# An index bound, without an error, on the row gathers of two graph-attention layers

## The diff under test

Every row gather names 32,767, the last node, as the largest allowed index, and states that a larger index is no error. No index of the data is larger, so the same rows are moved to the same places, in as many transfers. The other indirect transfers are as before.

```diff
         for k in range(GHALF):
-            pool.indirect_dma_start(self.got[:,par,k,:],None,self.table,bass.IndirectOffsetOnAxis(ap=self.ring[:,par,k:k+1].bitcast(u32),axis=0)).then_inc(self.gathered.of(k,par),16)
+            pool.indirect_dma_start(self.got[:,par,k,:],None,self.table,bass.IndirectOffsetOnAxis(ap=self.ring[:,par,k:k+1].bitcast(u32),axis=0),bounds_check=NODES-1,oob_is_err=False).then_inc(self.gathered.of(k,par),16)
     def pool(self,pool):
```

## The computation

```python
N_EDGES, M = 524288, 16*2048            # 524,288 edges over 32,768 nodes, in each layer
h = (x_flat @ W_gat).reshape(M, HEADS, NUM_EXPERTS)
a_src = (h * att_src).sum(-1)
a_dst = (h * att_dst).sum(-1)
e = jax.nn.leaky_relu(a_src[src] + a_dst[dst], negative_slope=0.2)
e_max = jax.ops.segment_max(e, dst, num_segments=M)
ee = jnp.exp(e - e_max[dst])
denom = jax.ops.segment_sum(ee, dst, num_segments=M)
alpha = ee / (denom[dst] + 1e-16)
msg = h[src] * alpha[:, :, None]        # a gather of rows by src
agg = jax.ops.segment_sum(msg, dst, num_segments=M).reshape(M, HEADS * NUM_EXPERTS) + b_gat
...
# edge_index is drawn in 0..M-1, so every src is a valid row
```

## Where the time went without the edit

| | before |
|---|---|
| time, median of 3 | 17012.78 us (17009.11 to 17023.56) |
| time of the profiled execution | 17003.46 us |
| its span | 17001.7 us |
| POOL busy | 9327.9 us (55%) |
| VectorE busy | 7702.4 us (45%) |
| TensorE matmul busy | 7102.4 us (42%) |
| ScalarE busy | 4686.0 us (28%) |
| software queue q0: packets, MB, share of 16 DMA engines | 316480, 142.21, 7.0% |
| first and last row gather start at | 2349.8 and 16506.9 us |

### Profiler output for the unedited kernel

The page is one execution under the profiler, slowest core; times in us unless marked ns, Lnnn a source line. Parts: engine busy times, 40 slices in busy tenths (PEclk is TensorE's granted clock), DMA queues, the critical chain, the costliest instruction groups (busy, mean ns, idle before and its releaser), DMA issues. The chain is left out here.

```text
span 17001.7 us, 239888 instructions
## 1 busy us (share of the span) xinstructions
PE 7102.4 (42%) x88554; PEld 3996.5 (24%) x88554; DVE 7702.4 (45%) x12056; ACT 4686.0 (28%) x8157; POOL 9327.9 (55%) x9811
## 2 busy tenths in 40 slices
PE   0169830135312212228899998861221221221216
PEld 0123310123101101114455555320110110110115
DVE  9988657654211111137799998431111111111126
ACT  0123233322101101118666665640110110110104
POOL 0012477777777777763011110347777777777765
PEclk9589865567656656669999999985665665665658
DMA  1011221134222222225211111442222222222227
GB/s 49 0 47 45 58 71 20 21 82 128 74 53 59 63 52 60 63 78 188 95 50 52 50 52 49 144 120 53 59 63 53 59 63 52 60 63 52 60 64 235
DMA packets 940101, 1174.32 MB, mean 69 GB/s; under 512 B 369892, under 2 KB 584901, under 8 KB 919877
## 3 DMA queue, kind: packets, MB, share of 16 engines
q1 hardware_dynamic: 396964, 576.07, 10.5%
q10 hardware_dynamic: 225888, 444.68, 7.7%
q0 software_dynamic: 316480, 142.21, 7.0%
HBM read 638.87 MB, written 523.25 MB: 68 GB/s over the span
## 5 line engine op out<-in xcount | busy, mean ns | idle before, releaser
L1007 POOL DMA_INDIRECT g_got<-table,g_ring x8192 | 7744.4, 945 | 2517.0 <-issue 2490.3
L1312 DVE TENSOR_TENSOR g_z<-g_gs,g_wide 128x512 f32<-128x512 f32 x64 | 44.0, 688 | 5359.1 <-DMA g_gs<-rows 5359.1
L1048 PE MATMUL g_ffn<-g_xn,g_w 128*128 128x512 f32 x1024 | 559.9, 691 | 3969.5 <-ACT g_hid L1062 3939.1
L1268 ACT ACTIVATE g_wide<-g_z 128x512 f32<-128x512 f32 x64 | 38.5, 601 | 6078.1 <-DVE g_z L1312 6078.1
L1048 PE MATMUL g0s_turn<-g_xn,g_w 128*128 128x512 f32 x1024 | 559.1, 690 | 2667.7 <-ACT g0s_ei L1062 2666.6
L573 POOL DMA_INDIRECT m2b_got<-dst,k_blki x256 | 260.2, 1017 | 2023.4 <-DVE m2b_le L585 1964.9
L1048 PEld LDWEIGHTS g_ffn<-g_xn,g_w 128*128 128x128 f32 x1024 | 191.6, 216 | 4291.7 <-ACT g_hid L1062 4192.5
L1048 PEld LDWEIGHTS g0s_turn<-g_xn,g_w 128*128 128x128 f32 x1024 | 191.6, 216 | 2989.1 <-ACT g0s_ei L1062 2918.1
L573 POOL DMA_INDIRECT cb_got<-dst,k_blki x256 | 251.5, 982 | 723.2 <-DVE cb_le L585 651.2
L1067 DVE TENSOR_TENSOR g_y<-g_ffn,g_b 128x512 f32<-128x512 f32 x256 | 177.1, 692 | 995.3 <-PE g_ffn L1054 967.6
L311 DVE TENSOR_TENSOR g0s_keys<-g0s_keys,g_wide 128x1024 f32<-128x1024 f32 (+1 forms) x354 | 460.3, 1300 | 355.3 <-ACT g_wide L449 355.3
(11 more groups left out here) (460 smaller groups left out, 19487.6 us busy)
## 6 DMA issues: line engine op xcount, KB each, us to landing
g_got<-table,g_ring POOLq DMA_INDIRECT x8192
ffn<-g_y ACTq DMA_DIRECT2D x128, 1024.0 KB, 4.9
g_yin<-ffn SPq DMA_DIRECT2D x128, 1024.0 KB, 6.2
rows<-g_got SPq DMA_DIRECT2D x512, 192.0 KB, 1.9
g_gs<-rows ACTq DMA_DIRECT2D x64, 1536.0 KB, 6.3
state<-g_out ACTq DMA_DIRECT2D x64, 1536.0 KB, 5.4
g_xn<-xn ACTq DMA_DIRECT2D x128, 256.0 KB
g_xin<-x SPq DMA_DIRECT2D x128, 256.0 KB
```

Source lines behind the costliest of these rows:

```text
L1007: pool.indirect_dma_start(self.got[:,par,k,:],None,self.table,bass.IndirectOffsetOnAxis(ap=self.ring[:,par,k:k+1].bitcast(u32),axis=0)).th ...
L1048: TE.matmul(self.hP[:,f,:],self.w1[:,e,f*P:f*P+P],self.xs[:,par,:],start=True,stop=True).then_inc(self.up,1)
```

## Forecast, written ahead of the run

The prediction took the GpSimd instruction stream of 8192 back-to-back gathers to bound the kernel. Adding 25 ns to each, 205 us, to the kernel's 17013 us gave 17210 us, with a range from 16850 to 17620 us.

## Measured

Run time went up by 2.5%.

The kernel is slower: 17449.11 us median of 3 (17425.26 to 17484.50) against 17012.78 us, +436.3 us. The ratio is 1.0252, with a 95% interval of 1.0238 to 1.0267. The profiled execution took 17484.5 us, the slowest of the three, and its span is 17482.7 us.

The account below looks back on a forecast made before the run.

Parts of the forecast that it names:

- What bounds the kernel: GpSimd's row gathers, two layers: issued back to back, VectorE waits without slack; one nanosecond per gather is 8.2 us.
- The price of one gather: Inside each of 8192 row gathers: comparing 128 indices and fetching a scalar costs some 25 ns, 205 us or 1.2%.
- The bounds taken for that price: Spread between indirect reads of 128 indices, 37 to 72 ns, giving 300 to 590 us over 8192 gathers.
- The loading of the bound: In the issue gap between row gathers: the bound is possibly loaded there; no separate size given.
- The ways to the other side: Row gathers not slower: 20 ns less each, 16849 us (faster, chance 0.25), or unchanged 17013 us (within 0.2%, chance 0.27).
- A cheaper tolerant form: Row gathers: tolerant form has less to do than preparing an error, 20 ns less each, 16849 us; faster had chance 0.25.
- the plain and the bounded gather do the same work: Row gathers: only a flag differs between forms, time stays at 17013 us; within 0.2% had chance 0.27.

## Looking back

### Why the prediction was right on the direction and wrong on the size

**The main cause.** Each of the 8192 row gathers became 55 ns longer inside the GpSimd instruction (945 to 1000 ns, 449.3 us in sum), because it was given a bound, and nothing beside that instruction stream hides it; the kernel took 436.3 us more. With the bound alone, the error kept, the kernel took 17559.76 us; with the flag alone it took 17015.67 us, as before.

**What bounds the kernel: right.** The prediction held that the gathers run back to back and that VectorE waits for them with no slack, so that a nanosecond on a gather is 8.2 us at the end. Between its first and last gather each layer became 222.6 and 227.2 us longer, VectorE's wait for a tile grew from 102.9 to 110.1 us, and a kernel in which three quarters of the gathers had a bound had 380.8 us more of gathering and took 387.5 us more. One reading was off, without effect: the prediction had VectorE start some 12 us after the last gather, but it counted from the start of the last but one. The last gather of the kernel before started at 16506.88 us and ended at 16507.82 us, and VectorE started 9.5 us after that, as it does in the changed kernel.

**The price of one gather: the step that failed.** The prediction put 25 ns on "a comparison over 128 indices and a scalar more to fetch", 205 us in sum, and so 17210 us. Measured were 54.8 ns and 449.3 us. The error is a factor of 2.2 in one term; 54.8 x 8192 on top of 17012.78 us gives 17462 us, against a measured 17449 us. The term was guessed as work on 128 indices. With the bound on gathers of 128, 64 and 32 indices the price was 55, 48 and 50 ns: nearly all of it is paid once for an instruction, whatever its size. That the direction came out right is therefore in part luck: no row priced the 25 ns, and the prediction gave slower a chance of only 0.48.

**The bounds taken for that price: not evidence.** The prediction read 37 to 72 ns out of the means of other indirect reads (982 and 1017 against 945 ns) and took a third of the larger. The median of those reads tells another story. The trace of line 573 of the kernel before (min/median/max in ns):

```profile
L573 POOL DMA_INDIRECT cb_got<-dst,k_blki x256: 939/945/1490, 963.2 to 1936.7; - x128
L573 POOL DMA_INDIRECT m2b_got<-dst,k_blki x256: 938/944/1325, 8273.2 to 10555.4; - x128
```

Their means of 982 and 1017 ns come from the longer ones among them: 62 of the 256 of the first and 84 of the 256 of the second took over 1000 ns, up to 1490 ns. The rest take about what a plain row gather takes. So the spread did not measure what another form of the instruction costs, and that it enclosed the measured 55 ns, and the range with it the measured time, was luck. The median and the extremes of the line would have shown it before the run.

**The loading of the bound: as a possibility named, and without effect.** The prediction allowed for the bound's loading in the gap between two gathers. The loading exists, 8192 MOVEs of 29 ns, but the gap stayed at 0.30 us, the MOVEs run some 16 us ahead, and with the bound held in one register the gather still took 997 ns and the kernel 17436.29 us.

**The ways to the other side.** A cheaper tolerant form: it exists, but only next to a bound. With a bound the tolerant gather took 1001 ns and the one with the error 1013 ns in one program. Without a bound the flag changed nothing, and the kernel before had no bound, so there was nothing to gain. That the plain and the bounded gather do the same work was wrong: the bounded one takes 55 ns more.

**What stays open.** What a bounded gather does in its 50 ns or so is not shown. Reading the bound from a register and a different way of working through the indices are both possible, and each bounded form tried would have both. Why the error form is 12 ns dearer was not taken apart either.

The Trainium skill, page "Perfetto Trace Analysis", section "DMA Instruction — SWDGE (GPSIMD)", says that the end the profiler reports for such a transfer is that of the descriptor generation on the last DSP, not the end of the data's movement. This case agrees: in the changed kernel the last gather ended at 16991.28 us, and the store that waits for its rows was issued only at 16992.78 us. By that rule the 55 ns lie in the time up to the end of descriptor generation and not in the movement of the rows. The runs also put them inside the instruction, since the gap after it stayed at 0.30 us.

### What to carry to other kernels

Where indirect transfers run back to back and set the pace, leave out a bound that the data cannot pass: here it costs 55 ns on 945 for each instruction, whatever its value and nearly whatever its number of indices. To price an instruction form, take median, minimum and maximum of a line; a mean that a quarter of long ones pulls up is no price. And before an argument is added to the busiest instruction, put both forms into one program, in groups of several slots: one trace then gives both lengths side by side. Compare the later ones of each group, since the first two after a change of form were some 10 ns longer here.

### What the runs showed of the hardware

- An indirect gather on GpSimd is nearly a fixed price: 951 ns for 128 rows of 96 B, 908 ns for 64, 872 ns for 32, each with a gap of 0.30 us. With a quarter of the rows the instruction is 8% shorter.
- A bound adds 48 to 55 ns to it, whether it is 32,767 or 2^30; with the error kept instead of tolerated it is 11 to 12 ns more (1011 against 1000 ns, and 1013 against 1001 ns in one program), on indices that are all within the bound. The flag without a bound changes nothing (944 ns).
- In a program of four forms in groups of four, the first two gathers after a change of form took 957 ns and the next two 944 ns (plain), or 1006 and 997 ns (with the bound and the flag).
- The sequencer's register MOVEs run about 16 us ahead of the gathers that use them and cost next to nothing: with all 8192 taken away a gather was 3 ns shorter (997 against 1000 ns).
- The software queue's share of the DMA engines went from 7.0% to 7.8% with an unchanged time (the flag alone), and to 6.8% in a kernel that was 387.5 us slower (a bound on three quarters of the gathers): such a share, for the same packets, is not by itself a cause.
